# Spread values in a cleared buffer: the heads of a quad as four accumulated products of 128 columns

**Profiler page.** The page is one execution under the profiler, slowest core; times in us unless marked ns, Lnnn a source line. Parts: engine busy times, 40 slices in busy tenths (PEclk is TensorE's granted clock), DMA queues, the critical chain, the costliest instruction groups (busy, mean ns, idle before and its releaser), DMA issues. The chain is left out here.

```text
span 2011.2 us, 35857 instructions
## 1 busy us (share of the span) xinstructions
PE 1768.9 (88%) x10982; PEld 1372.5 (68%) x10982; DVE 1304.1 (65%) x3574; ACT 920.3 (46%) x3205; POOL 780.1 (39%) x803
## 2 busy tenths in 40 slices
PE   3899999999999998889898999899998998887874
PEld 1577677776777788766575887678777775564663
DVE  1567776777867643256676777678767686675643
ACT  1222222222222222287765566556565567776621
POOL 1445556565655621323242222322214224343444
PEclk9899999999989999899898999889999999997977
DMA  5605122520601088842015661276333535552766
GB/s 157 224 5 171 51 74 68 190 109 8 146 20 59 31 310 261 298 146 85 27 27 188 199 201 47 63 256 219 99 145 102 164 113 147 143 164 67 198 181 200
DMA packets 171307, 269.70 MB, mean 134 GB/s; under 512 B 24364, under 2 KB 103662, under 8 KB 170862
## 3 DMA queue, kind: packets, MB, share of 16 engines
q1 hardware_dynamic: 148894, 237.69, 37.2%
q0 software_dynamic: 12288, 25.19, 4.1%
q10 hardware_dynamic: 9936, 4.53, 0.8%
HBM read 202.44 MB, written 82.91 MB: 142 GB/s over the span
## 5 line engine op out<-in xcount | busy, mean ns | idle before, releaser
L1901 POOL DMA_INDIRECT list<-xn,pos x192 | 191.3, 997 | 323.1 <-DVE pos L1595 192.3
L1971 POOL TENSOR_TENSOR hid<-tg,uc 128x512 f32<-128x512 f32 x168 | 217.9, 1297 | 230.3 <-DVE tg L1684 229.2
L1255 ACT ACTIVATE probT<-B 128x512 f32<-128x512 f32 x256 | 158.6, 620 | 212.9 <-PE B L880 212.4
L1303 ACT ACTIVATE tg<-up 128x512 f32<-128x512 f32 x168 | 100.3, 597 | 299.1 <-PE up L994 286.4
L1003 PEld LDWEIGHTS Y<-wd,hid 128*128 128x128 f32 x1344 | 180.2, 196 | 72.9 <-issue 45.1
L1249 ACT ACTIVATE prob<-up,nmax 128x128 f32<-128x128 f32 x588 | 209.8, 392 | 2.9 <-DVE nmax L1446 2.9
L1681 DVE TENSOR_TENSOR uc<-up,ytmp 128x512 f32<-128x512 f32 x168 | 114.9, 684 | 143.2 <-PE up L994 125.2
L994 PE MATMUL up<-x2T,wg 128*128 128x512 f32 x336 | 200.8, 680 | 2.7 <-DVE tg L1684 2.7
L1788 DVE COPY xsT<-Y 128x128 f32<-128x128 f32 x262 | 75.1, 287 | 188.7 <-PE Y L1036 188.4
L1003 PE MATMUL Y<-wd,hid 128*128 128x128 f32 x1344 | 181.2, 279 | 5.7 <-DVE x L1689 5.6
L994 PE MATMUL up<-x2T,wu 128*128 128x512 f32 x336 | 180.1, 619 | 0.0
(11 more groups left out here) (243 smaller groups left out, 3960.6 us busy)
## 6 DMA issues: line engine op xcount, KB each, us to landing
w_tile<-wt SPq DMA_DIRECT2D x46, 768.0 KB, 4.7
list<-w_tile SPq DMA_DIRECT2D x21, 1536.0 KB, 14.3
w_tile<-wt SPq DMA_DIRECT2D x45, 512.0 KB, 5.3
w_tile<-wt SPq DMA_DIRECT2D x55, 321.0 KB, 3.5
wg<-list SPq DMA_DIRECT2D x262, 64.0 KB
wd<-wt SPq DMA_DIRECT2D x20, 768.0 KB
list<-wu SPq DMA_DIRECT2D x193, 64.0 KB
wd<-wt SPq DMA_DIRECT2D x16, 512.0 KB
```

The lines of the kernel that those rows point to most:

```text
L1255: act.activation(probT[:, (2 * r + i) % 4, :, :], B4[:, :, :], ACT.Copy).then_inc(probT_done.sem, 1)
L1901: pool.indirect_dma_start(out=list_to(K, g)[:, :], in_=xn2[:, t, :], in_offset=None, out_offset=bass.IndirectOffsetOnAxis(ap=pos[:, g, s, ...
L1971: pool.tensor_tensor(hid[:, n % HRING, :], tg[:, n % 2, :], uc[:, n % 2, :], ALU.mult)\
```

**Old kernel.**

| | us |
|---|---|
| median of 3 runs (lowest, highest) | 2015.2 (2001.98, 2015.51) |
| the profiled execution | 2013.27 |
| its span, from the first to the last instruction | 2011.2 |
| busy in it: PE, DVE, ACT, POOL | 1768.9, 1304.1, 920.3, 780.1 |
| mean granted clock of PE (1 is 2.4 GHz) | 0.942 |

**Task.**

```
q = (query @ Wq + bq)  -> 16 heads of 8
k = (key @ Wk + bk)    -> 16 heads of 8
v = (value @ Wv + bv)  -> 16 heads of 8
attn = softmax(q k^T * 8 ** -0.5)          # per head, 128 x 128
out  = attn @ v                            # per head, 128 x 8
x    = x + (heads of out side by side) @ Wo + bo
```

**Change tried.** Only layers 2 and 3 compute in another way.

- The values go into `spread_values`, 128 partitions and 5 blocks of 512 columns (and 24 more): each head has 32 columns of its own, with its 8 values at columns 24 to 31 and zeros elsewhere. The blocks are used as a ring (`value_block`), so read_values writes one or two pieces for a group: 25 instructions instead of 16.
- The buffer is cleared once on POOL, in the last trip, after layer 0's last hidden product; ao and uc lie in the same memory until then. POOL's next work there is count_before of layer 1 (L1877).
- weigh_values issues 16 products instead of 4: for head i of quad j a window of 32 columns of spread_values that begins 24 - 8i columns into the head's own part, so that the 8 values stand at columns 8i to 8i + 7 of the window and the rest is zero; times that head's 128 columns of probT. The four i of a quad are summed in PSUM, in the 128 columns of D that belong to block t.
- pick_heads becomes read_heads: one copy of 128 x 128 from D into ao_sum.
- The wait for ao_done in weigh_values becomes one for aoT_done of all groups before.

```diff
+VA_BLOCKS = T + 1
-        va = sb("va", [P, 2, T, P])
+        spread_values = sb("spread_values", [P, VA_BLOCKS * N + N // HEADS - HD])
+        ao, uc = (spread_values[:, at:at + some] for at, some in ((0, N), (N, 2 * N)))
...
+        def value_block(K, g, t):
+
+            return (T * CHAIN.index((K, g)) + t) % VA_BLOCKS
...
-                pe.wait_ge(ao_done.sem, ao_done.at(K, g, t))
-                for j in range(4):
-                    cols = slice(32 * j, 32 * j + 32)
-                    mm = pe.matmul(D[cols, :], va[:, g % 2, t, cols], probT[:, j, :, :].rearrange("p i q -> p (i q)"),
-                                   start=True, stop=True)
+                pe.wait_ge(aoT_done.sem, aoT_done.at(K, g, 0))
+                for i in range(4):
+                    for j in range(4):
+                        first = N * value_block(K, g, t) + 32 * (4 * j + i) + 24 - HD * i
+                        mm = pe.matmul(D4[32 * j:32 * j + 32, t, :], spread_values[:, first:first + 32], probT[:, j, i, :],
+                                       start=(i == 0), stop=(i == 3), skip_group_check=True)
                 mm.then_inc(av_done.sem, 1)
...
             def read_values(K, g):
                 act.wait_ge(proj[K > 0].sem, proj[K > 0].at(K, g, 3))
-                act.activation(va[:, g % 2, :, :], X4[:, :, :], ACT.Copy).then_inc(proj_read[K > 0].sem, 1)
+                if (K, g) == CHAIN[0]:
+                    act.wait_ge(values_cleared, 1)
+                b = value_block(K, g, 0)
+                for t0, t1 in ((0, min(T, VA_BLOCKS - b)), (VA_BLOCKS - b, T)):
+                    if t0 < t1:
+                        to = N * value_block(K, g, t0) + 24
+                        ins = act.activation(
+                            spread_values[:, to:to + N * (t1 - t0)].rearrange("p (h e) -> p h e", e=32)[:, :, 0:HD],
+                            X[:, t0 * P:t1 * P].rearrange("p (h d) -> p h d", d=HD), ACT.Copy)
+                ins.then_inc(proj_read[K > 0].sem, 1)
...
-            def pick_heads(K, g, t):
-
+            def read_heads(K, g, t):
                 dve.wait_ge(av_done.sem, av_done.at(K, g, t + 1))
-                dve.tensor_tensor(ao[:, :, :], D4[:, :, :], head_mask.unsqueeze(2).to_broadcast([P, 4, P]),
-                                  ALU.mult).then_inc(ao_done.sem, 1)
-                dve.wait_ge(ao_done.sem, ao_done.at(K, g, t + 1))
-                dve.tensor_reduce(ao_sum[:, :], ao[:, :, :].rearrange("p i q -> p q i"), AX.X, ALU.add)\
-                    .then_inc(ao_summed.sem, 1)
+                dve.tensor_copy(ao_sum[:, :], D4[:, t, :]).then_inc(ao_summed.sem, 1)
...
+                    if g == GROUPS and s == 20:
+                        pool.wait_ge(hid_ready.sem, hid_ready.at(0, GROUPS - 1, TRIP))
+                        pool.memset(spread_values[:, :], 0.0).then_inc(values_cleared, 1)
```

**Effect.** Run time went down by 0.97%.

| | before | after |
|---|---|---|
| median, us (lowest to highest, 7 runs each) | 2013.66 (2001.98 to 2015.51) | 1991.82 (1987.30 to 2004.11) |
| the profiled execution | 2013.27 | 1987.30 |
| its span | 2011.2 | 1985.5 |
| mean granted clock in it | 0.942 | 0.944 |

The ratio is 0.9903, with a 95% interval of 0.9876 to 0.9929: some 20 us less, against 1992 us predicted. The gain lies right at the 1% that a measurement of this kernel can tell from no change, and the interval reaches to both sides of that bound.

What follows compares the result with a forecast made beforehand. PE's own products bound the middle, waits between engines the two ends. 2013.3 us - 18 (gaps) - 3 (exponentials) - 4 (clock) + 3 (weight loads) + 1 (ACT) = 1992 us; 8-in-10 range 1968 to 2050.

Steps and rivals of the forecast that it cites:

- The saving on DVE: DVE's pick of heads: a copy replaces product and sum, freeing 1.50 us a block, 96 us over 64 blocks.
- The gaps in the time: PE's idle time for DVE's tile copies behind the pick: 24 us would go, three quarters kept, 18 us gained.
- the first rival: DVE's freed time goes to other waits, such as PE's on ACT: 2005 to 2013, say 2008 us; chance 0.20.
- the sign of that case: PE's waits for ACT growing by 10 us would show that freed time goes to other waits.
- half as much: Place of the gain: mostly after 1660 us, half as much between 1099 and 1660, none before.
- A span that falls before 1099: Sign of a wrong prediction: no PE gap behind a pick was counted before 1099 us.
- The clock: Denser PE work from 1760 to 1935 us wins back granted clock: 4 us taken, bounds 0 and 18.
- The exponentials: Earlier maxima (L1446) on DVE shorten PE's 20.8 us of waits for ACT's exponentials: 3 us gained.
- The price on PE: Weight loads of L890's sixteen products, 32 a block instead of 8, nearly hide: 0.05 us a block, 3 us cost.
- The second rival: Weight loads at L890 do not hide: 0.89 us a block, 57 us, giving 2046 us; chance 0.20.
- The waits, ACT and POOL: PE's wait for aoT_done costs 0, ACT's spread writing 1 us, POOL's clearing about 2.3 us hidden in idle time.
- The sum: Whole kernel: 2013.3 - 18 - 3 - 4 + 3 + 1 = 1992 us, 1.1% less than the median of 2015.2.

Runs made afterwards that it cites:

- DVE's part alone: Kernel before, DVE's product and sum replaced by one copy of D's first 128 columns, leaving out the choice of heads: 1992.98 us, ratio 0.989.
- PE's part alone: Changed kernel with DVE's old work, a product of 128x512 and a sum over four, put back: 2014.33 us, ratio 1.0002.
- the read behind the tile turns: Changed kernel with its 128x128 copy moved behind the first tile turns in DVE's list: 1994.37 us, ratio 0.9916.
- the pick behind them: Kernel before with DVE's product and sum moved behind the first tile turns, all work kept: 2038.66 us, ratio 1.0122.
- half the saving: Changed kernel with DVE's product of 128x512 put back in place of the copy, without the sum: 2000.08 us, ratio 0.9931.
- the last 18 blocks alone: Changed kernel with DVE's old product and sum in the first 46 of 64 blocks, short copies only in the last 18: 2003.78 us, ratio 0.9954.
- the first 46 alone: Changed kernel with short copies only in the first 46 of 64 blocks, DVE's old product and sum in the last 18: 2001.99 us, ratio 0.9964.
- the loops exchanged: Changed kernel with the sixteen products' two loops exchanged, so one column group's four heads stand together: 2070.37 us in a single run.

**Why the prediction was right, step by step.**

**The saving on DVE** was the right step and the right place. It alone gives the ratio 0.989 and the products alone 1.0002. Per block 86.9 / 64 = 1.36 us went, not 1.50; the starts in the timelines say the same, 1.69 - 0.32 = 1.37. The term that was off is the copy, taken as 0.19 from copies that stand in a row; from its start to the next it took 0.32.

**The gaps in the time** were sized too high, 18 us. The waits for the copies of results in the profiled pair fell from 24.4 to 16.2 and not by two thirds, because part of what was saved went straight to another wait: probT and hidden tiles (16.2 and 9.4 us over the two layers became 20.6 and 13.3). That is the first rival, which came true in part: 8.7 us of 15.3 given back in the profiled pair. That PE's waits for ACT grow by 10 us was named as the sign of that case. By place, 7.2 us of gaps had been counted before 1660 and 13.6 after; the kernels with short copies in one part gained 7.2 and 9.3, the clock's share included. So "half as much" before 1660 as after is not borne out, though intervals of some 5 us each way do not exclude it. What was given back lies at the end, as the prediction said: from the block at 1660 on, the waits for DVE fell from 32.5 to 20.0 us in the profiled pair while those for ACT's prob, probT and hid rose from 17.3 to 25.6; between 1095 and there, DVE's fell from 15.5 to 11.9 and ACT's rose only from 12.3 to 13.0.

A span that falls before 1099 was to be a sign of being wrong. In the first 16 blocks (to 1095 in before) PE's idle time is 28.5 us in both kernels; that stretch is 2.8 us shorter in after, with 6.8 us less at the lower clock, and 1.0 us longer in DVE's part alone. So there is no gain by DVE's waits there, and single executions show no other.

**The clock** was sized too low: 4 us taken, with a bound of 18. All runs together show 20 us less at the lower level, worth about 10 us, and the profiled pair 37.5, worth 18.7. The traces of layers 2 and 3 bear out the even split. With DVE's long work (before, and PE's part alone) PE's idle time is 125.5 and 129.5 us, and 161.4 and 142.8 us are at the lower level; with its short copy (after, DVE's part alone, the read behind the tile turns) it is 117.9, 116.3 and 117.8, and 123.9, 145.4 and 127.0. In the mean that is 10 us of idle time less and 20 us less at the lower level.

That the clock goes along with the gaps fits most kernels: its mean over the runs is 0.9392 for before and 0.9400 with PE's part alone; 0.9436 for the changed kernel, 0.9450 with DVE's part alone and 0.9447 with the read behind the tile turns; and 0.9363 with the pick behind them, where PE's waits grew. It is not in proportion: half the saving (0.9437) and the last 18 blocks alone (0.9437) have the whole of it, the first 46 alone 0.9409. No experiment changed the clock without the waits, so the direction of cause is argued and not shown.

**The exponentials**, 3 us for earlier maxima, were wrong: that wait stayed (20.8 and 20.9 us), and in DVE's part alone it was 20.7.

**The price on PE** was right in kind. The loads hide: 1.01 us a block, 0.015 us more on the average over the full-clock blocks, so some 1 us in all where 3 were taken. (Not 57 but 55 blocks of before take the 1.00 us that the prediction read; 7 take 1.87, as it says, and 2 lie between.) The second rival, 57 us, is out. The rule of the Trainium skill that would have brought it (TensorE: Matmul & The Clock Gate, Part 3, that a load overlaps products in flight only where the row groups differ) does not hold here as it stands: all 32 loads of a block use all 128 rows and lie within 0.81 us beside the products, and with the loops exchanged even the loads of one column group run during that group's own products. The same Part of the Trainium skill also has a load pulled ahead where it targets the background weight buffer; no run here shows which buffer a load went to.

**The waits, ACT and POOL** held. The spread writing costs 10.1 us in 25 instructions where 16 took 9.6: 0.5 us busy, where 1 was taken. The clearing and what stands behind it on POOL, beside the earlier trace rows:

```profile
742.84 2.24 POOL L1998 MEMSET spread_values<- 128x2584 f32 x1
...
754.10 0.73 POOL L1888 TENSOR_TENSOR eq<-eq,const 128x256 f32<-128x256 f32 x1 [9.01 <-DVE eq L1511]
```

2.24 us against the estimate of 2.3, and 9.01 us of idle time still stand behind it.

**The sum** thus came out at 1992, within 1 us of the median, by luck: its errors cancel. About 10 us came from the gaps less all costs, where 18 + 3 - 4 = 17 stood, and about 10 from the clock, where 4 stood. Of how much of the gain lies before 1660 the profiled pair alone would be a poor witness: block starts of single executions with the same code differ by some 5 us there, so the two kernels with the copies in one part, with 12 runs each, count for more.

**What to carry to other kernels.**

A saving on an engine that is busy two thirds of the time is worth what the waits behind it are worth, less what the next engine's waits take back. Count the gaps behind each instance and expect the next engine to take a good part of them (here 24 us counted, about 10 kept); what the clock gives back is a term of its own, here by estimate as large as what was kept. Moving late work further back in an in-order list can cost more than it wins: here it took 1.2% more time, as the rest of DVE's slot came later.

Sixteen short products in column groups, with a load each, cost no more here than four long ones as long as neighbours in the list go to different column groups (1.01 us a block against 1.00); the same products ordered group by group took 2.4 times as long.

**What the runs showed of the hardware.**

- A load of 32 columns and 128 rows (0.110 us) ran during a product of the same column group, with products of 128 columns starting every 0.109 us (loops exchanged, the block at 884.77). In the changed kernel the passes come every 0.109 us too, four abreast (the block at 1202.88).
- With the loops exchanged, the first load of the next column group starts beside the sixth of the eight loads of the group before, 0.467 us after that group's start. No semaphore stands between the sixteen products; what held the next group until then no run here shows.
- PE's time in layers 2 and 3 splits well: the length, less PE's idle time before its products, less half the time at the lower clock, is 1142.2 - 125.5 - 80.7 = 936.0 before, 1117.2 - 117.9 - 62.0 = 937.3 after and 1173.1 - 146.2 - 91.2 = 935.7 with the pick behind the tile turns; the other kernels lie between 935 and 940, but for the one with the loops exchanged, which has 1027.8. What differs between the rest is idle time and clock. With the pick behind the tile turns the two grew together (20.7 us and 10.5).
